# One routing chain for all ten tiles instead of three, its scatters in one train, and two pieces of work moved into the stage of the experts' jobs

### Which function is being tuned?

```python
x = x + _L1_gnn_ref(_layernorm(x), edge_index, W1, b1, W2, b2)     # before
def _L1_ffn_ref(hidden_states, gate_weight, w1, w2):
    x = hidden_states.reshape(-1, D)
    gate_logits = x @ gate_weight.T
    top_vals, top_idx = jax.lax.top_k(gate_logits, TOP_K)          # 2 of 16
    routing_w = jax.nn.softmax(top_vals, axis=-1)
    mask = jnp.any(top_idx[:, :, None] == jnp.arange(E)[None, None, :], axis=1)
    h = jax.nn.silu(jnp.einsum('td,efd->tef', x, w1))
    counts = jnp.sum(mask, axis=0)
    h_sum = jnp.einsum('tef,te->ef', h, mask.astype(h.dtype))
    h_mean = h_sum / jnp.maximum(counts, 1)[:, None].astype(h.dtype)
    y_mean = jnp.einsum('ef,edf->ed', h_mean, w2)
    y_mean = jnp.where((counts > 0)[:, None], y_mean, 0.0)
    out = jnp.einsum('tk,tkd->td', routing_w, y_mean[top_idx])
```

### What was edited?

All ten tiles go through the routing chain at once, after the logits of the last tile, and then all twenty scatters follow. The transposes of `bw` and the copies behind them go to the start of `jobs`, ahead of the first job. The load of `w2` is cut into four pieces, issued ahead of the Silu of jobs 2, 8, 14 and 20, and the loop of ScalarE over the jobs is written out. Buffers move with it: `XH` is freed before `jobs`, and `ym` lies in the region of the ring.

```diff
-BATCHES = ((0, 4), (4, 8), (8, 10))
+BATCHES = ((0, 10),)
@@ blend, tensor
             for t in range(2, NT):
                 sums(t)
                 rest(t)
-                if t == 6:
-                    counts(0)
                 turn(t - 1)
             logits(NT - 2)
             turn(NT - 1)
-            counts(1)
             logits(NT - 1)
-            counts(2)
-            pe.wait_ge(S["bw_ok"], 1)
-            for t in range(NT):
-                ins = pe.transpose(PS[:, 5 + t // 4, (t % 4) * TN:(t % 4 + 1) * TN], bw[:, t, :, :].rearrange("p j i -> p (j i)"), P["ident"][0:TN, 0:TN])
-            ins.then_inc(S["rT"], 1)
+            counts(0)
@@ blend, vector
                 if t >= 2:
                     taken(t - 2)
-                if t == 5:
-                    choose(0)
-                if t == 6:
-                    place(0)
-                if t == 7:
-                    owners(0)
-            choose(1)
             taken(NT - 2)
-            place(1)
             taken(NT - 1)
-            choose(2)
-            place(2)
-            owners(1)
-            owners(2)
-            step(dve.tensor_tensor(jx[:, 0, :], jx[:, 0, :], jx[:, 1, :], ALU.add))
-            step(dve.tensor_tensor(jx[:, 0, :], jx[:, 0, :], jx[:, 2, :], ALU.add))
+            choose(0)
+            place(0)
+            owners(0)
@@
-            dve.wait_ge(S["rT"], 1)
-            dve.wait_ge(S["lg_mm"], NT)
-            for q, n in enumerate((500, 500, 250)):
-                dve.tensor_copy(xs[:, 500 * q:500 * q + n], PS[:, 5 + q, 0:n]).then_inc(S["rT_ok"], 1)
@@ jobs, tensor
                 pe.sem_inc(S["s_ok"], 1)
+                for t in range(NT):
+                    ins = pe.transpose(PS[:, 5 + t // 4, (t % 4) * TN:(t % 4 + 1) * TN], bw[:, t, :, :].rearrange("p j i -> p (j i)"), P["ident"][0:TN, 0:TN])
+                ins.then_inc(S["rT"], 1)
                 pe.wait_ge(w1_in, 32)
@@
-                pe.wait_ge(S["w2_in"], 16)
+                pe.wait_ge(S["w2_in"], 64)
@@ jobs, vector
+                dve.wait_ge(S["rT"], 1)
+                for q, n in enumerate((500, 500, 250)):
+                    dve.tensor_copy(rT[:, 500 * q:500 * q + n], PS[0:TN, 5 + q, 0:n]).then_inc(S["rT_ok"], 1)
                 with dve.Fori(0, JOBS // JU) as i:
@@ jobs, scalar
-                act.wait_ge(S["xT"], JU + 2)
-                act.dma_start(w2[:, :, :, :], w2t).then_inc(S["w2_in"], 16)
-                with act.Fori(0, JOBS // JU) as i:
-                    for r in range(JU):
-                        act.wait_ge(S["h_mm"], i * JU + (r + 1))
-                        act.wait_ge(S["sum_mm"], i * JU + (r + 2))
-                        act.activation(hh[:, r % 2, :], PS[:, 2 + r % 2, 0:H1], ACT.Silu).then_inc(S["s_ok"], 1)
+                for j in range(JOBS):
+                    if j % JU == 2 and j < 4 * JU:
+                        at = slice(4 * (j // JU), 4 * (j // JU) + 4)
+                        act.dma_start(w2[:, at, :, :], w2t[:, at, :, :]).then_inc(S["w2_in"], 16)
+                    act.wait_ge(S["h_mm"], j + 1)
+                    act.wait_ge(S["sum_mm"], j + 2)
+                    act.activation(hh[:, j % 2, :], PS[:, 2 + j % 2, 0:H1], ACT.Silu).then_inc(S["s_ok"], 1)
```

More of the change, by code:

```diff
@@ L1205, with blend @@
 CONV = """a_ok agg_mm u_ok h_ok turned hT_ok p_mm hi_ok lo_ok sel_mm hx_ok o_mm b_ok x_ok dve var_ok std_ok nm_ok xh_ok xT_ok xs_ok lg_mm
-    lg_ok made oh_ok cum_mm to_ok sub_ok exp_ok bw_ok rT rT_ok"""
-def blend(nc, P, st, A, Ac, X, PS, hs2, hx, rx, dis, wide, gate, gate_in, w1_loads, w1_in, xb):
+    lg_ok made oh_ok cum_mm to_ok sub_ok exp_ok bw_ok"""
+def blend(nc, P, st, A, Ac, X, PS, hs2, hx, rx, dis, wide, rows, gate, gate_in, w1_loads, w1_in, xb):
     S, sel = st.S, P["sel"]
     S["sent"] = st.kept_sem("sent")
[L1213 to L1216, removed]
+    xs, gw = wide("xs1", [128, NT * TN]), wide("gw", [128, KC, NX])
+    lg, l2, cand, rev = wide("lg1", [TN, NT, NX]), wide("l2", [TN, NT, NX]), wide("cand", [TN, 2, NT, NX]), wide("rev", [TN, NT, NX])
+    both, oh, r = wide("both", [TN, NT + 3, NX]), wide("oh", [TN, 2, NT, NX]), wide("r", [TN, 2, NT, NX])
+    mx, ms, dst, dsti = wide("mx", [TN, 2, NT]), wide("ms", [TN, NT]), wide("dst", [TN, 2, NT]), wide("dsti", [TN, 2, NT], I32)
     mv, rs, rt, nm = wide("mv1", [TN, NT, 2]), wide("rs", [TN, NT]), wide("rt", [TN, NT]), wide("nm", [TN, NT])
@@ L1221, in blend @@
     onej, jm, rc = wide("onej", [128, JOBS, NX]), wide("jm", [1, JOBS], I32), wide("rc", [128, NX])
+    XH = rows.enter_context(nc.sbuf_tensor("XH1", [TN, NT, D], F32, side="right"))
     bw = P["bw"].rearrange("p (t j i) -> p t j i", t=NT, j=4)
-    P.update(rT=xs, onej=onej, jm=jm, rc=rc, ym=XH)
+    P.update(rT=xs, onej=onej, jm=jm, rc=rc)
     C0, C1, BF, AF, NW, IN, BB, AA, AB, ZZ, GG = range(11)
@@ L1234, in _ @@
         def _(pool):
-            pool.iota(rev[:, :, :], [[0, 4], [-1, NX]], base=NX, channel_multiplier=0, allow_small_or_imprecise_dtypes=True).then_inc(S["made"], 1)
+            pool.iota(rev[:, :, :], [[0, NT], [-1, NX]], base=NX, channel_multiplier=0, allow_small_or_imprecise_dtypes=True).then_inc(S["made"], 1)
             pool.iota(jc[:, :], [[128, JOBS]], base=0, channel_multiplier=0, allow_small_or_imprecise_dtypes=True).then_inc(S["made"], 1)
@@ L1470, in _ @@
             dve.tensor_tensor(bw[:, :, :, 0:4], oh[:, 0, :, :].rearrange("p t (j i) -> p t j i", j=4), oh[:, 1, :, :].rearrange("p t (j i) -> p t j i", j=4), ALU.add).then_inc(S["bw_ok"], 1)
-            dve.wait_ge(S["rT"], 1)
-            dve.wait_ge(S["lg_mm"], NT)
-            for q, n in enumerate((500, 500, 250)):
-                dve.tensor_copy(xs[:, 500 * q:500 * q + n], PS[:, 5 + q, 0:n]).then_inc(S["rT_ok"], 1)
 def jobs(nc, P, X, PS, w1, w1_in, spare, w2t, xb, out):
-    with Stage(nc, P, "mix", "dve2 z_ok w2_in xT xT_ok h_mm s_ok sum_mm mean_ok y_mm y_ok o_mm x_ok out_ok") as st:
+    with Stage(nc, P, "mix", "dve2 z_ok w2_in xT xT_ok h_mm s_ok sum_mm mean_ok y_mm y_ok rT rT_ok o_mm x_ok out_ok") as st:
         S = st.S
         xin = [st.sem(f"xin{r}") for r in range(JU)]
-        onej, jm, rc, rT, ym = P["onej"], P["jm"], P["rc"], P["rT"][0:TN, :], P["ym"][:, 0, :]
+        onej, jm, rc, rT, ym = P["onej"], P["jm"], P["rc"], P["rT"][0:TN, :], spare[0:TN, 2 * D:3 * D]
+        bw = P["bw"].rearrange("p (t j i) -> p t j i", t=NT, j=4)
         xbs, xbT = spare[:, 0:JU * D].rearrange("p (r d) -> p r d", r=JU), spare[:, JU * D:JU * D + 2 * D].rearrange("p (r d) -> p r d", r=2)
@@ L1548, in _ @@
                 ins.then_inc(S["y_mm"], 1)
+                pe.wait_ge(S["rT_ok"], 3)
                 pe.wait_ge(S["y_ok"], 1)
@@ L1615, in program @@
         A = A0[0:TN, :, :]
-        right = ExitStack()
-        with sb("asum", [128, NT * 128]) as asum, sb("dis", [TN, NT]) as dis, sb("rx", [NS, N], F32R) as rx, sb("sel", [TN, NT, NS], F32R) as sel, \
+        asum = ctx.enter_context(sb("asum", [128, NT * 128]))
+        right, rows = ExitStack(), ExitStack()
+        with sb("dis", [TN, NT]) as dis, sb("rx", [NS, N], F32R) as rx, sb("sel", [TN, NT, NS], F32R) as sel, \
                 sb("zt", [128, D]) as zt:
@@ L1648, in program @@
                     w1a, w1b = wide("w1a", [128, NX, 2, H1]), flat[:, 0:NX * 2 * H1].rearrange("p (e c n) -> p e c n", e=NX, c=2)
-                    blend(nc, P, st, A, Ac, X, PS, hs2, hx, rx, dis, wide, gate, gate_in, ((w1a[:, :, :, :], w1[:, 0]), (w1b, w1[:, 1])), w1_in, xb1)
+                    blend(nc, P, st, A, Ac, X, PS, hs2, hx, rx, dis, wide, rows, gate, gate_in, ((w1a[:, :, :, :], w1[:, 0]), (w1b, w1[:, 1])), w1_in, xb1)
         for tag in ("sw", "p1"):
             P["held"][tag].close()
+        rows.close()
         jobs(nc, P, X, PS, (w1a, w1b), w1_in, flat[:, NX * 2 * H1:], w2, xb1, out)
```

### What did one profiled run look like?

The page is one execution under the profiler, slowest core; times in us unless marked ns, Lnnn a source line. Parts: engine busy times, 40 slices in busy tenths (PEclk is TensorE's granted clock), DMA queues, the critical chain, the costliest instruction groups (busy, mean ns, idle before and its releaser), DMA issues. The chain is left out here.

```text
span 1156.0 us, 13142 instructions
## 1 busy us (share of the span) xinstructions
PE 807.9 (70%) x3451; PEld 572.6 (50%) x3452; DVE 579.0 (50%) x1326; ACT 224.2 (19%) x475; POOL 473.6 (41%) x429
## 2 busy tenths in 40 slices
PE   3534466514786787876778797198999897169994
PEld 2423356502554554554665343145665676159971
DVE  7864444406888787882855232542333255512222
ACT  3341222101113222223321000012111232012210
POOL 1777777767777777774503100303000003400000
PEclk9765555556989898997556899598999998579997
DMA  9222223325655555523602594504400306493302
GB/s 227 79 102 102 104 106 109 109 100 158 162 140 140 136 138 134 137 65 125 281 1 67 150 362 130 172 8 176 152 1 1 147 1 217 107 396 104 100 18 89
DMA packets 75343, 145.98 MB, mean 126 GB/s; under 512 B 17717, under 2 KB 43175, under 8 KB 72493
## 3 DMA queue, kind: packets, MB, share of 16 engines
q1 hardware_dynamic: 47289, 81.93, 22.2%
q0 software_dynamic: 22656, 44.21, 12.6%
q10 hardware_dynamic: 5316, 18.96, 4.7%
HBM read 94.97 MB, written 50.04 MB: 125 GB/s over the span
## 5 line engine op out<-in xcount | busy, mean ns | idle before, releaser
L184 POOL DMA_INDIRECT work<-hv_dram,we x176 | 206.2, 1172 | 62.1 <-issue 53.4
L178 POOL DMA_INDIRECT rec_dram<-we,posI x168 | 171.7, 1022 | 78.0 <-issue 42.4
L501 PE MATMUL PS<-we 128*125 128x500 bf16 x528 | 135.6, 368 | 70.4 <-DVE we L423 41.6
L505 PE MATMUL PS<-we 128*125 128x257 f32 x352 | 115.9, 413 | 25.6 <-DVE we L436 24.9
L501 PEld LDWEIGHTS PS<-we 128*125 128x125 bf16 x528 | 77.2, 149 | 112.8 <-DVE we L423 46.7
L470 PE MATMUL PS<-work 128*128 128x128 f32 x336 | 74.5, 403 | 60.0 <-DVE work L318 51.2
L470 PEld LDWEIGHTS PS<-work 128*128 128x128 f32 x336 | 69.5, 307 | 70.4 <-DVE work L318 58.1
L423 DVE TENSOR_SCALAR we<-iota_h,we 128x1250 bf16<-128x1250 f16 x176 | 94.1, 596 | 0.0
L505 PEld LDWEIGHTS PS<-we 128*125 128x125 f32 x352 | 57.2, 204 | 48.7 <-issue 33.9
L1565 DVE COPY A<-PS 128x512 f32<-128x512 f32 x36 | 24.9, 691 | 79.6 <-PE PS L1507 79.6
L994 PE MATMUL PS<-we,sw_xbT 128*96 128x512 f32 x128 | 59.7, 612 | 0.0
(11 more groups left out here) (363 smaller groups left out, 1412.5 us busy)
## 6 DMA issues: line engine op xcount, KB each, us to landing
we<-rec_dram SPq DMA_DIRECT2D x176, 130.0 KB, 2.2
we<-expert_w_d SPq DMA_DIRECT2D x16, 1024.0 KB, 12.5
xb<-zt SPq DMA_DIRECT2D x1, 9216.0 KB, 26.8
A<-xb SPq DMA_DIRECT2D x36, 256.0 KB, 2.7
w1a<-w_d SPq DMA_DIRECT2D x1, 4096.0 KB, 12.4
A<-w_d SPq DMA_DIRECT2D x1, 4096.0 KB, 15.1
xb<-zt SPq DMA_DIRECT2D x1, 3072.0 KB, 11.0
sw_ebr<-expert_b_d SPq DMA_DIRECT2D x16, 192.0 KB, 4.7
```

Of the source, the lines that this page charges most:

```text
L178: pool.indirect_dma_start(out=rec_dram, out_offset=bass.IndirectOffsetOnAxis(ap=posI[:, k:k + 1], axis=0), in_=pl[:, g % 4, j, :], in_offs ...
L184: pool.indirect_dma_start(out=G[:, g % RG, j, :], out_offset=None, in_=hv_dram, in_offset=bass.IndirectOffsetOnAxis(ap=rec[:, g % RG, j, R ...
L501: pe.matmul(PS[0:TN, q3, 0:n3], oB[:, g % 4, j, 0:TN], oD[:, g % 2, j, 500 * q3:500 * q3 + n3], start=False, stop=True, skip_group_check=True)
L505: pe.matmul(PS[0:TN, 2, 250:507], oF[:, g % 4, j, :], M[:, g % 2, j, :], start=False, stop=True, skip_group_check=True).then_inc(S["agg_mm ...
```

### What were the times without the change?

| | |
|---|---|
| median of 3 runs | 1158.79 us (1153.4 to 1160.67) |
| the profiled execution | 1157.78 us, its span 1156.0 us |
| mean granted TensorE clock | 0.794 of full speed |
| PE, DVE, POOL, ACT busy | 70%, 50%, 41%, 19% of the span |

### Faster or slower?

The kernel now needs 0.99% more time.

| | before | after |
|---|---|---|
| median | 1158.36 us (9 runs, 1153.4 to 1160.67) | 1168.92 us (9 runs, 1163.77 to 1174.2) |
| ratio | | 1.0099, 95% interval 1.0072 to 1.0126 |
| span of the profiled execution | 1156.0 us | 1167.2 us |
| mean granted TensorE clock | 0.794 | 0.790 |

What follows compares the result with a forecast made beforehand. Bound by routing and GpSimd's scatters before the jobs block, by the ring's loads behind w2 in its first two rounds; 21.4 - 11 - 0.3 is 10 us, giving 1169 us, range 1162 to 1176 us.

Steps and rivals of the forecast that it cites:

- The tail costs 21.4 us: Ahead of the jobs block: eight scatters once hidden under the aggregation and nine microseconds of later start are exposed, +21.4 us.
- The steps of the chain: Behind the last tile's logits, ending at 978.6 us: choice to 983.0, counts to 988.3, placing to 993.1 us.
- The choice of two experts for each node: Routing chain after the logits: 12 dependent steps on 160 elements, 0.35 us each plus a gap, ending at 983.0 us.
- The counts on TensorE: Routing chain after the choice: 22 matmuls at no less than 0.23 us, ending at 988.3 us.
- The placing: From the end of the counts to the first scatter: an estimated 4.8 us for ten tiles, ending at 993.1 us.
- With w2 in pieces the jobs block gives 11 us: Jobs block: pieces of a quarter should fit within the ring's depth of six jobs, about -11 us.
- The wait for the ring: Jobs block, w2 issued whole: TensorE waits 9.12 us for the ring at 1040.32 us; pieces should remove this.
- the half-speed start: First job behind the ring's gap: half pace, 2.07 us for its first four matmuls, put at 2 us in all.
- The transposes of bw: Jobs block: they mostly hide behind the first load of the ring; no size given.
- 0.3 us goes with the part of the chain inside the tile loop: Tile loop: the chain's part there goes, giving back some 0.3 us.
- The rival: Scatter train: quiet, scatters go 1.0 us apart instead of 1.48, giving back 9.6 us, ending at 1159 us.

### Why was the prediction right?

The measured outcome, 1% slower, has one main cause. The one routing chain behind the last tile moves the end of the scatters back by 21 us (21.4 us in the traces), and loading w2 in four pieces gives back only 10 to 11 us of them in the traces. With three chains restored and the rest of the change kept the kernel took 1145.42 us (ratio to before 0.9915, the change's 1.0099); with w2 whole restored and the rest kept it took 1181.34 us (1.0214). The forecast was 1169 us, and 1168.92 was measured. The mechanism carried that forecast, but a hit within 0.1 us is luck: single runs of the change lie between 1163.77 and 1174.2 us, and three terms below missed by 0.7 to 0.9 us, some one way and some the other.

- *The tail costs 21.4 us: nine microseconds of later start, and eight scatters that were hidden.* The mechanism was right. Counted from the copy of the last transposed tile, the last scatter ends at 46.6 us instead of 25.3, 21.4 later. With the eight scatters of tiles 0 to 3 left out the train took 17.6 us instead of 29.5: 11.9 us are the eight scatters, and 9.4 us the later start. They cost their full issue time because the train is bound by GpSimd, 1.18 us and a gap of 0.30 for each scatter, and because the jobs block begins only when all rows have landed. By its own terms (a start at 993.1 us, nineteen steps of 1.48 us and one scatter) the forecast ends at 1022.4 us and not at 1022.8; the train began at 993.25 us and its steps averaged 1.49 us, and so the written figure came out.
- *The steps of the chain.* The choice of two experts for each node (12 steps on 160 elements) ended at 983.1 us for a forecast of 983.0. The counts on TensorE (22 matmuls) were sized too long, 4.6 us for 5.3, with no less than 0.23 us allowed for each. They began 0.22 us apart at a granted clock of 0.50, but from 986.9 us on the clock was granted in full (1.00) and the last ones came 0.12 us apart. The placing, from the end of the counts to the first scatter, was sized too short, 5.5 us for 4.8. Its steps on VectorE grew by 0.9 us, near the 0.8 allowed; the other 0.7 us is that the first scatter came 0.96 us behind its row numbers and not 0.30, as in the second batch of before. The two misses of 0.7 us cancel, which is luck too.
- *With w2 in pieces the jobs block gives 11 us.* It gave 10.1 by the traces. The wait for the ring, 9.12 us, and the half-speed start behind it are gone, as foreseen: with w2 in pieces as the only edit to the kernel before, 11.3 us went from the block, 1144.04 us in all. Against that kernel the change lost 1.2 us again at the head of the block: 0.2 us ahead of the first product with w1, and 1.0 us from there to the product of the third job, which took 7.1 us in the change, 6.0 us with the pieces alone and 5.7 us before. TensorE ran at half the clock (granted 0.50) until about 1041.5 us, 10.0 us into the block; in the kernel before the full clock came 7.0 us into it. That term was not in the sum.
- *The transposes of bw (the combination weights) mostly hide behind the first load of the ring.* They do. From the first instruction of the jobs block to the first product with w1 it takes 5.2 us before and 5.4 after.
- *0.3 us goes with the part of the chain inside the tile loop.* This is neither shown nor refuted. From the first tile's addition to X to the last one's, the loop took 64.36 us before and 64.02 us after; but with the same code in it, it took 63.95 us in the kernel before with w2 in pieces, and 65.23 us in the change with w2 whole.
- *The rival: in a quiet train the scatters go 1.0 us apart, and the kernel ends at 1159 us.* It was false. With VectorE at rest from 998.2 us on they still go 1.48 to 1.49 us apart, 1003.75 to 1005.24 us for example.

On the cost of a scatter the Trainium skill (DMA: Bandwidth & Descriptors, "Anatomy of one DMA — SWDGE (gpsimd) path") has descriptor generation as a small, variable part of the time of one DMA, with the remark "You can emit a lot of descriptors before the incremental cost shows up". Taken to hold for an indirect scatter of 125 rows, it would make eight more of them cheap to issue; here each held GpSimd for 1.18 us and the eight cost 11.9 us, so the measurement decides.

Why one large load holds up another queue's small ones: in the kernel before, w2 (8 MB, issued by ScalarE) took 24.5 us to land while the DMA engines were wholly busy at 416 GB/s. The ring's eighth load (256 KB, issued by SyncE 0.14 us behind w2) took 24.6 us, where the loads of later rounds took some 2.6 us. It was wanted some 15.5 us after its issue, and so TensorE waited 9.12 us. The Trainium skill (DMA: Bandwidth & Descriptors, "Issuing engines are not separate DMA queues") says that DMAs of different issuing engines run on the same 16 engines and interleave. The trace agrees, and it shows what the interleaving was worth. The queue of w2 (q10) and that of the ring (q1) from 1018 to 1036 us, as packets, MB and share of the 16 engines:

```profile
q10 hardware_dynamic: 113, 7.41, 96.6%
q1 hardware_dynamic: 117, 0.23, 3.4%
```

The two queues moved about as many packets, but one of w2 held 64 KB and one of the ring 2 KB, so that the ring got 3% of the engines. Cut in four, each piece of 2 MB lands in 7.6 us and no load of the ring takes over 7.0 us. That is less than the 15 us that six jobs of 2.56 us last, and no job waits. The written-out loop of ScalarE and the later issue of the first piece came with the cutting and were not tried by themselves.

### What carries over to other kernels?

Merging batches of a routing chain saves small vector steps, a gain that the traces here do not resolve, and exposes the transfers that left early: count what each later scatter costs on the engine that issues it, here 1.48 us, before counting the steps saved. A large prefetch beside a ring of small loads should be cut into pieces that land in less time than the ring is deep. And a change with two halves of opposite sign is worth parting: here the kernel before with nothing but w2 in pieces takes 1144.04 us, where the kernel before takes 1156.50 us.

### What did the runs show of the hardware?

- The first scatter of a train comes 0.96 us after its row numbers are written when GpSimd had been idle for 58 us (before, first batch) or 94 us (after), and 0.30 us after them when it had been idle for 15 us (before, second batch). What makes the difference was not tried.
- Of the twenty scatters of the kernel before, one took 1.76 us, the third of the first batch, which left while tiles were still being aggregated; the others took 1.18 to 1.22 us. In the change all twenty took 1.17 to 1.26 us. What held that one up was not tried.
- The clock at the head of the jobs block differs between kernels with the same instructions there. With three chains and the moved transposes, the first product with w1 ran at the full 2.4 GHz (four matmuls in 1.13 us); in the change it ran at half of that (2.07 us, granted clock 0.50 from 1031 to 1041 us) and the full clock was there at about 1041.5 us. That is 9.7 us after TensorE's first matmul of the block, against 3.9 us with three chains. TensorE had been idle for 22 us in the one and 44 us in the other, but also 31 us with the eight scatters left out, where the full clock came after 9.3 us. These are single profiles, so it stays open whether the idle time or chance decides. That the throttled state is the default and activity releases it is in the Trainium skill (TensorE: Matmul & The Clock Gate, "Part 1: The HAM clock gate (the "warmup" mystery)"). The traces agree: in all six profiles the block began at half the clock and went on at the full one.
